# A graph layer on one core: degrees by one-hot products, split fills, and a subtraction moved from GpSimd to VectorE

**Profile.** The page is one execution under the profiler, slowest core; times in us unless marked ns, Lnnn a source line. Parts: engine busy times, 40 slices in busy tenths (PEclk is TensorE's granted clock), DMA queues, the critical chain, the costliest instruction groups (busy, mean ns, idle before and its releaser), DMA issues.

```text
span 3259.0 us, 37340 instructions
## 1 busy us (share of the span) xinstructions
PE 2822.3 (87%) x11661; PEld 1988.3 (61%) x11661; DVE 1994.3 (61%) x3497; ACT 1072.1 (33%) x1730; POOL 1374.9 (42%) x1145
## 2 busy tenths in 40 slices
PE   4289898988399994899899999999999899999998
PEld 3166676665266663566566666666666566666666
DVE  4378888787289986555556555555545555555542
ACT  1066666665122222222223222323322223322222
POOL 1079898888266765222232222232222132222131
PEclk7599999999699996899999999999999999999999
DMA  9844444443799982010001110001110001110100
GB/s 376 312 115 104 90 103 96 97 101 65 155 227 236 236 205 82 16 38 26 26 26 38 38 38 26 26 25 38 38 38 25 25 25 38 38 38 25 33 6 26
DMA packets 186681, 270.07 MB, mean 83 GB/s; under 512 B 64998, under 2 KB 65126, under 8 KB 186456
## 3 DMA queue, kind: packets, MB, share of 16 engines
q1 hardware_dynamic: 124632, 206.02, 22.5%
q0 software_dynamic: 51456, 41.69, 7.1%
q10 hardware_dynamic: 10496, 21.30, 1.8%
HBM read 164.35 MB, written 104.36 MB: 82 GB/s over the span
## 4 chain that ended last, share of the span: by engine, by line
PE 50%; DVE 7%; issue 3%; ACT 0%; DVEq 0%
PE bank L110 12%; PE bank L111 11%; PE bank L112 11%; PE bank L1566 9%; PE bank L1558 3%; PE bank L1550 2%; PE bank L1489 2%; DVE w_v L1813 1%; DVE gates L1773 1%; DVE z L1825 1%; DVE zn_lo L1728 1%; DVE rest L1778 1%; PE bank L1540 1%; DVE place L1769 1%; DVE parts L1777 0%
## 5 line engine op out<-in xcount | busy, mean ns | idle before, releaser
L1458 POOL TENSOR_TENSOR halves<-hid,halves 128x500 fp32r<-128x500 f32 x160 | 200.4, 1252 | 928.1 <-ACT halves L1676 928.1
L1820 DVE TENSOR_TENSOR hid<-hid,bank 128x500 f32<-128x500 f32 x160 | 108.0, 675 | 421.3 <-PE bank L1550 421.3
L110 PE MATMUL bank<-w_lo,halves 128*125 128x512 f32 (+1 forms) x720 | 344.7, 479 | 0.0
L1676 ACT ACTIVATE halves<-hid 128x500 fp32r<-128x500 f32 x160 | 99.3, 621 | 700.4 <-DVE hid L1820 700.4
L1566 PE MATMUL bank<-kvp,qz 128*125 128x512 f32 x640 | 298.6, 609 | 6.5 <-DVE qz L1790 4.2
L110 PE MATMUL bank<-x_lo,w_hi 128*128 128x500 f32 (+1 forms) x720 | 291.9, 405 | 1.9 <-DVE x_lo L1735 1.9
L111 PE MATMUL bank<-x_hi,w_lo 128*128 128x500 f32 (+1 forms) x720 | 288.5, 401 | 0.0
L112 PE MATMUL bank<-x_hi,w_hi 128*128 128x500 f32 (+1 forms) x720 | 287.7, 400 | 0.0
L111 PE MATMUL bank<-w_hi,halves 128*125 128x512 f32 (+1 forms) x720 | 283.5, 394 | 0.0
L112 PE MATMUL bank<-w_hi,halves 128*125 128x512 f32 (+1 forms) x720 | 283.4, 394 | 0.0
L1788 DVE RECIPROCAL rden<-bank 128x500 f32<-128x500 f32 x80 | 262.6, 3283 | 31.0 <-PE bank L1558 31.0
(11 more groups left out here) (334 smaller groups left out, 6930.6 us busy)
## 6 DMA issues: line engine op xcount, KB each, us to landing
agg<-zeros SPq DMA_DIRECT2D x16, 1300.0 KB, 16.3
agg<-zeros ACTq DMA_DIRECT2D x16, 1300.0 KB, 16.0
mean<-agg SPq DMA_DIRECT2D x20, 910.0 KB
xn<-in_x SPq DMA_DIRECT2D x20, 896.0 KB
u<-in_x SPq DMA_DIRECT2D x20, 896.0 KB
u_dram<-u SPq DMA_DIRECT2D x20, 896.0 KB
w_proj<-in_x SPq DMA_DIRECT2D x20, 896.0 KB
z<-u_dram SPq DMA_DIRECT2D x20, 896.0 KB
```

The lines of the kernel that those rows point to most:

```text
L110: pe.matmul(out, weights[0], moving[1], start=first, stop=False)
L1458: pool.tensor_tensor(gated_lo[0:rows, n % 2, :], whole, gated_hi[0:rows, n % 2, :].bitcast(F32), ALU.subtract).then_inc(s_gl, 1)
L1820: dve.tensor_tensor(hid[:, n % 2, :], hid[:, n % 2, :], bank[6][:, 0:G], ALU.mult).then_inc(s_hm, 1)
```

**Starting point.**

- time, median of 3 runs: 3264.13 us (3261.7 to 3266.51)
- profiled execution: 3260.78 us, span 3259.0 us
- PE / PEld busy: 87% / 61%
- DVE / POOL / ACT busy: 61% / 42% / 33%
- first stage and fills (to the edge stage's first normalisation): 0 to 161 us
- edge stage: 161 to 840 us
- conv stage: about 865 to 1210 us
- in 480 to 560 us: PE, POOL, DVE busy: 73.0, 72.1, 66.2 of 80 us
- in 1040 to 1120 us: PE, DVE, POOL busy: 77.0, 72.0, 55.9 of 80 us

**Computes.**

```python
xn = _layernorm(x, axis=-1)
msg = batchnorm(xn)[src]
agg = segment_sum(msg, dst, num_segments=N)
deg = segment_sum(ones(E), dst, num_segments=N)
agg = agg / maximum(deg, 1.0)[:, None]
conv_out = relu(agg @ W_conv + b_conv)
...
k_phi = elu(k) + 1.0
kv = k_phi.T @ v
```

**Modification.** The degrees no longer travel with the sums. In the first stage VectorE splits each destination into a tile number and a row within it, GpSimd makes two one-hot rows of them for each of the 80 tiles of edges (in batches of 16, two buffers that lie in w_proj and w_conv), and TensorE multiplies them into an 80 by 125 table of degrees, which is turned and inverted once. The rows of agg shrink to 512 columns, and the loads and additions of count columns go. Eleven of the 16 fills of the first table stay in the first stage; five come behind the first loads of x in the edge stage. ScalarE waits for these loads before it issues the 16 fills of the second table. The loads of w_v, w_proj and w_conv move to the end of the edge stage. The subtraction for the low half of x moves from GpSimd to VectorE, between phi_min and phi_sum. The comparison of destinations no longer writes a count.

```diff
+ZERO_FIRST = 11
...
-                    sp.dma_start(w_v[:, :, :], qkv[:, :, 2 * D:3 * D]).then_inc(s_wv, 16)
-                    sp.dma_start(w_proj[:, :, :], a["L0_mix_w_proj"].rearrange("(c p) n -> p c n", p=P)).then_inc(s_wv, 16)
-                    sp.dma_start(w_conv[:, :, :], a["L0_gnn_W_conv"].rearrange("(c p) n -> p c n", p=P)).then_inc(s_wv, 16)
...
-                    for k in range(ZERO_DMAS):
-                        sp.dma_start(agg_z[k], zeros[:, :, :].broadcast_to([P, 5, AGG_W])).then_inc(s_zeroed[0], 16)
+                    for k in range(ZERO_FIRST):
+                        sp.dma_start(agg_z[k], zeros[:, :, :].broadcast_to([P, 5, D])).then_inc(s_zeroed[0], 16)
...
+                    pool.wait_ge(s_place, 1)
+                    for b in range(NT // BATCH):
+                        wait(pool, s_deg, b - 1)
+                        for n in range(BATCH):
+                            k = slice(b * BATCH + n, b * BATCH + n + 1)
+                            pool.tensor_scalar(in_tile[b % 2][0:R, n, :], tile_no[0:R, :], dst_tile[0:R, k], None, ALU.is_equal)
+                            i = pool.tensor_scalar(in_row[b % 2][0:R, n, :], row_no[0:R, :], dst_row[0:R, k], None, ALU.is_equal)
+                        i.then_inc(s_hot, 1)
...
                     pe.matmul(bank[4][:, :], delta_sel[:, :], att_out[:, :], start=True, stop=True).then_inc(s_att, 1)
 
+                    for b in range(NT // BATCH):
+                        pe.wait_ge(s_hot, b + 1)
+                        for n in range(BATCH):
+                            m = pe.matmul(bank[5][0:NT, 0:R], in_tile[b % 2][0:R, n, :], in_row[b % 2][0:R, n, :],
+                                          start=(b + n == 0), stop=(b == NT // BATCH - 1 and n == BATCH - 1))
+                        m.then_inc(s_deg, 1)
+                    pe.wait_ge(s_deg_in, 1)
+                    pe.transpose(bank[6][0:R, 0:NT], deg_in[:, :], ident[0:NT, 0:NT]).then_inc(s_deg_t, 1)
...
+                    dve.wait_ge(s_deg, NT // BATCH)
+                    dve.tensor_copy(deg_in[:, :], bank[5][0:NT, 0:R]).then_inc(s_deg_in, 1)
+                    dve.wait_ge(s_deg_t, 1)
+                    dve.tensor_scalar(deg_has[0:R, :], bank[6][0:R, 0:NT], 1.0, None, ALU.min)
+                    ch.link(dve.tensor_scalar(deg_rec[0:R, :], bank[6][0:R, 0:NT], 1.0, None, ALU.max))
+                    ch.link(dve.reciprocal(deg_rec[0:R, :], deg_rec[0:R, :]))
...
                         dma_rows(sp, xn[par][0:R], x_g[s], s_x[par])
+                        if isinstance(s, int) and s == 1:
+                            agg_z = agg[0].rearrange("(p k r) w -> k p r w", p=P, r=5)
+                            for k in range(ZERO_FIRST, ZERO_DMAS):
+                                sp.dma_start(agg_z[k], zeros[:, :, :].broadcast_to([P, 5, D])).then_inc(s_zeroed[0], 16)
...
-                            now_s, now_par, c = tile_at(s, par, j, 1)
-                            if live(now_s):
-                                x_low(now_s, now_par, c)
                             if live(behind):
                                 key_sum(behind, b)
...
-                        act.activation(sums[0:R, c, D:D + 1], count[par][0:R, c:c + 1], ACT.Copy)
-                        act.activation(sums[0:R, c, 0:D], bank[5][0:R, :], ACT.Copy).then_inc(s_ec, 1)
+                        act.activation(sums[0:R, c, :], bank[5][0:R, :], ACT.Copy).then_inc(s_ec, 1)
...
+                    for k in range(2):
+                        act.wait_ge(s_x[k], 32)
                     for k in range(ZERO_DMAS):
-                        act.dma_start(agg_z[k], zeros[:, :, :].broadcast_to([P, 5, AGG_W])).then_inc(s_zeroed[1], 16)
-                    act.wait_ge(s_ch, 1)
+                        act.dma_start(agg_z[k], zeros[:, :, :].broadcast_to([P, 5, D])).then_inc(s_zeroed[1], 16)
                     stream(act, step)
...
                             if live(s):
                                 phi_min(s, j)
+                            now_s, now_par, c = tile_at(s, par, j, 1)
+                            if live(now_s):
+                                x_low(now_s, now_par, c)
+                            if live(s):
                                 same_rows(ch, s, par, j)
                                 phi_sum(s, j)
...
-                        dma_rows(sp, count_b[par][0:R], agg_g[1][s][:, :, D:AGG_W], s_agg[par])
...
-                            pool.tensor_tensor(mean[par][0:R, c, D:AGG_W], mean[par][0:R, c, D:AGG_W], count_b[par][0:R, c, :], ALU.add)
...
-                        ch.link(dve.tensor_scalar(deg[0:R, 0, :], mean[par][0:R, :, D], 1.0, None, ALU.max))
-                        ch.link(dve.reciprocal(deg[0:R, 1, :], deg[0:R, 0, :]))
```

More of the change, by code:

```diff
@@ L22 @@
 SPRAY = 112
-AGG_W = 520
 AGG_ROWS = 10240
 ZERO_DMAS = AGG_ROWS // (P * 5)
+ZERO_FIRST = 11
+ROUND = 12582912.0
 LN_EPS = 1e-5
@@ L131, in gps_layer_kernel @@
     out_g = out.rearrange("(s c p) d -> s p c d", c=C, p=R)
-    agg = [nc.dram_tensor(f"agg{k}", [AGG_ROWS, AGG_W], F32, kind="Internal").ap() for k in range(2)]
+    agg = [nc.dram_tensor(f"agg{k}", [AGG_ROWS, D], F32, kind="Internal").ap() for k in range(2)]
     agg_g = [k[0:N, :].rearrange("(s c p) d -> s p c d", c=C, p=R) for k in agg]
@@ L168, in gps_layer_kernel @@
         block_mask = sb(mid, "block_mask", [P, P])
+        deg_rec = sb(mid, "deg_rec", [P, NT])
+        deg_has = sb(mid, "deg_has", [P, NT])
         first = ExitStack()
@@ L176, in gps_layer_kernel @@
         dst_rows = sb(first, "dst_rows", [P, E], I32)
-        zeros = sb(first, "zeros", [P, 1, AGG_W])
+        zeros = sb(first, "zeros", [P, 1, D])
         s_dst = sem("s_dst")
@@ L187, in gps_layer_kernel @@
             node_no = sb(st, "node_no", [P, 1])
+            tile_no = sb(st, "tile_no", [P, NT])
+            row_no = sb(st, "row_no", [P, R])
+            dst_tile = sb(st, "dst_tile", [P, NT])
+            dst_row = sb(st, "dst_row", [P, NT])
+            deg_in = idx_f[:, 0, :]
             before = sb(st, "before", [P, R], BF16)
@@ L197, in gps_layer_kernel @@
             halves_of_w = w_qk[:, :, :].rearrange("p c n -> p (c n)").bitcast(BF16)
+            room = [w[:, :, :].rearrange("p c n -> p (c n)").bitcast(BF16) for w in (w_proj, w_conv)]
+            in_tile = [w[:, 0:BATCH * NT].rearrange("p (t e) -> p t e", t=BATCH) for w in room]
+            in_row = [w[:, BATCH * NT:BATCH * (NT + R)].rearrange("p (t e) -> p t e", t=BATCH) for w in room]
             match, earlier = [halves_of_w[:, k * BATCH * R:(k + 1) * BATCH * R].rearrange("p (t e) -> p t e", t=BATCH)
@@ L229, in gps_layer_kernel @@
             s_dup = sem("s_dup")
+            s_place = sem("s_place")
+            s_hot = sem("s_hot")
+            s_deg = sem("s_deg")
+            s_deg_in = sem("s_deg_in")
+            s_deg_t = sem("s_deg_t")
             s_att_in = sem("s_att_in")
@@ L286, in _ @@
                     ch.link(pool.memset(block_mask[64:P, 64:P], 1.0))
+                    ch.link(pool.iota(tile_no[:, :], pattern=[[1, NT]], base=0, channel_multiplier=0,
+                                      allow_small_or_imprecise_dtypes=True))
+                    ch.link(pool.iota(row_no[:, :], pattern=[[1, R]], base=0, channel_multiplier=0,
+                                      allow_small_or_imprecise_dtypes=True))
                     ch.link(pool.iota(node_no[:, :], pattern=[[0, 1]], base=N, channel_multiplier=1,
@@ L445, in _ @@
                     dve.tensor_scalar(spare[0:R, :], dst_f[0:R, :], -1.0, node_no[0:R, 0:1], ALU.mult, ALU.add).then_inc(s_dup, 1)
+                    ch.link(dve.tensor_scalar(dst_tile[0:R, :], dst_f[0:R, :], 1.0 / R, -0.496, ALU.mult, ALU.add))
+                    ch.link(dve.tensor_scalar(dst_tile[0:R, :], dst_tile[0:R, :], ROUND, None, ALU.add))
+                    ch.link(dve.tensor_scalar(dst_tile[0:R, :], dst_tile[0:R, :], -ROUND, None, ALU.add))
+                    dve.scalar_tensor_tensor(dst_row[0:R, :], dst_tile[0:R, :], -float(R), dst_f[0:R, :], ALU.mult, ALU.add).then_inc(s_place, 1)
                     dve.wait_ge(s_att_in, 16 * 7)
@@ L519, in gps_layer_kernel @@
             same = [sb(st, f"same{i}", [P, C, R]) for i in range(2)]
-            count = [sb(st, f"count{i}", [P, C]) for i in range(2)]
-            sums = sb(st, "sums", [P, C, AGG_W])
+            sums = sb(st, "sums", [P, C, D])
             ph = sb(st, "ph", [P, 2, D])
@@ L569, in load @@
                         dma_rows(sp, xn[par][0:R], x_g[s], s_x[par])
+                        if isinstance(s, int) and s == 1:
+                            agg_z = agg[0].rearrange("(p k r) w -> k p r w", p=P, r=5)
+                            for k in range(ZERO_FIRST, ZERO_DMAS):
+                                sp.dma_start(agg_z[k], zeros[:, :, :].broadcast_to([P, 5, D])).then_inc(s_zeroed[0], 16)
+                        if isinstance(s, int) and s == NG - 1:
```

(45 more changed lines are left out.)

**Forecast.** The prediction took GpSimd and TensorE to share the bound in the edge stage, with TensorE nearly full in the conv stage. 62 us gained against 51 lost at the start gave 3253 us, range 3212 to 3292.

**Effect.** Run time went up by 1.7%.

The changed kernel takes 3319.1 us (median; 3318.3 to 3321.15), the kernel before 3264.75 us in the same comparison: a ratio of 1.0168 (95% interval 1.0151 to 1.0186), 54 us slower. The profiled execution has a span of 3316.6 us against 3259.0.

A forecast was written before the change was run, and what follows sets the result against it.

The forecast's parts named there:

- The start: First stage: three of five one-hot batches, 96 GpSimd operations at 0.28 us, start only behind TensorE's last attention product: 27 us.
- The 4 us for the turn and the reciprocal: End of the first stage: turning the table of degrees and inverting it adds 4 us.
- The fills: Behind the first stage: five more fills and the loads of x enter ScalarE's fill-issuing stretch, about 12 us more.
- GpSimd holding VectorE off in the attention chain: First stage: the first two one-hot batches may delay VectorE in the attention chain, 8 us more.
- the case for the slower side: Attention chain: 64 GpSimd operations at 343 ns hold VectorE off, some 20 us more, about 3285 us; chance of slower 0.36.
- The edge stage: Low half of x on VectorE gives GpSimd slack; most of TensorE's wait goes: 2.7 us a group, 54 us over 20.
- The conv stage: Conv stage loses VectorE's 1.04 us and four small GpSimd additions a group; with TensorE nearly full, 8 us gained.

**Why the prediction was wrong.**

The forecast was 3253 us: 62 us gained (54 in the edge stage, 8 in the conv stage) against 51 lost at the start. Measured: 3319.1 us, about 20 gained (13.7 between the start of the edge stage and its end, 0.9 and 5.8 behind it) and 71 lost. Of the 69 us between the forecast gain of 11 us and the loss of 57.6 us in the profiled execution, 40 are edge-stage gain that did not come, 20 the longer start and 7 the feed-forward part. The main cause of the slowdown itself is the start: the first stage ended at 161.3 us instead of 109.9, and the fills and loads behind it took 70.6 us instead of 51.0.

- **The start, right in kind, too small.** The forecast had three of five batches of one-hots begin only behind the attention's last product; the trace shows GpSimd idle for 43 us and then 96 operations from 107.5 to 157.3 us. The term was mis-sized: 0.28 us an operation was taken, 27 us in all, below the nearest row (343 ns for an operation with two inputs on eight columns); they took 0.52 us each, 49.8 us. The 4 us for the turn and the reciprocal were right (157.3 to 161.3). With two more buffers and earlier products the first stage ended at 137.5 us, so the wait behind the attention cost 24 us; the other 28 are the one-hot work itself, which beside VectorE's search takes 104 us.
- **The fills, right in kind, too small.** 12 us were forecast for five fills and the loads of x moved into ScalarE's stretch, 19.6 measured. With all fills of the first table back in the first stage, where the DMA engines idled for 92 us, ScalarE's issue took 45.2 instead of 57.65 us: 12.4 us were the five fills. The rest is mainly that ScalarE now begins only when the loads of x have landed, 12.9 us after VectorE's last instruction; before, it issued at once. (In that kernel the wait was 13.0 us, and 5.4 us came back because the issue then took less than the 50.7 us before.)
- **GpSimd holding VectorE off in the attention chain** (8 us forecast, 20 more in the case for the slower side): nothing. The chain's last product began 0.6 us earlier than before. It was the other way round where both ran at once: VectorE's long operations held GpSimd. The sum of that slower case was off too: 62 us gained against 77 lost is 3279 us, and about 3285 was written.
- **The edge stage: the step that failed.** "With the low half of x on VectorE, hidden behind the exponential, GpSimd gets slack and I expect most of that wait to go": 2.7 us a group were forecast, TensorE's wait fell by 1.0 (3.2 to 2.2) and a group by 0.8 (79 tiles at 7.66 instead of 7.86 us). The subtraction is not hidden. It has both operands in SBUF and waits for GpSimd's operations on 512 columns, as the small product in the statistics chain did before: 1.44 us on average where it takes 0.68 alone, up to 3.5 in the 16 of 52 tiles where one was running or about to. The stall moved from one chain to another, and there the high half of phi and GpSimd's next operation wait for it (ScalarE waits 1.6 us a tile for phi's second half, 0.3 before; its wait for phi's first half fell from 1.6 to 0.8). With the comparison keeping its sum, the move and the rest of the change brought 0.10 us a tile (7.86 to 7.76), no more than kernels with the same edge stage differ by (7.60 to 7.69).
- **What the forecast did not see at all: the comparison without its sum.** Dropping the count looked like two instructions less. Alone in the kernel before it cost 0.48 us a tile, 7.86 to 8.34, because the comparison then waits for GpSimd: 1.57 us instead of 0.41. Of 47 comparisons 20 were held, each to 0.1 us behind the end of a GpSimd operation on 512 columns; with the sum none of 50 was, though 16 came about as close. In the changed kernel the comparison behind the subtraction waits less (0.88 us), and putting the sum back gained nothing (7.76 us a tile). So the move, worth little where the comparison keeps its sum, also covers a loss that another part of the change would have made: with the subtraction back on GpSimd a tile took 8.38 us.
- **The conv stage**: 8 us forecast, 5.8 and 0.9 measured.
- **The feed-forward part** was 7.1 us longer in the profiled execution, with the same work. It was 2010 to 2019 us in five variants of the changed kernel and 2023 us in the kernel before with only the comparison altered, so it is not put down to the change. It follows the clock granted to TensorE: 0.953 on average before and 0.950 after, and length times granted clock is 1913 us in both. Why the clock varies stays open.

What VectorE and GpSimd do to each other here is what the Trainium skill states in "SBUF — State Buffer", section "Who interferes with whom": the two share one pair of SBUF ports, a VectorE instruction with two SBUF inputs contends with a GpSimd instruction that reads SBUF, and an instruction with a scalar can enter modes that take the pair, but not "the form that also writes out its accumulator". The traces agree on each: the subtraction took 0.68 us alone and up to 3.5 beside GpSimd, and beside GpSimd the comparison took at most 0.34 us with its sum and up to 3.6 without.

**What to carry to other kernels.**

Before a side computation is added to a stage, count its operations at the price of the nearest measured one and look at where its consumer stands in program order: a producer with two buffers stops after two batches if the consumer's engine is busy with something else. An instruction that moves from GpSimd to VectorE keeps waiting for GpSimd if both its operands lie in SBUF; place it by what is behind it in VectorE's order, not by what gap it fills. Put behind the second half of phi, the subtraction made a tile 0.37 us longer (8.03 instead of 7.66), for the comparison then took its place beside GpSimd. And removing an unused output can change an instruction's form and make it wait for another engine: time the smaller form before counting it as a gain.

**What the runs showed of the hardware.**

- A GpSimd comparison with a scalar took 0.47 us for 80 columns and 0.60 us for 125 (back to back 0.52 on average): 45 columns more cost 0.13 us, so that, as an estimate from these two, about half of the 0.47 us does not depend on the columns.
- A VectorE comparison of 125 int32 columns without its sum took 0.28 us undisturbed and 0.83 to 1.80 us on average in the six kernels where it ran beside GpSimd; with its sum it took 0.33 and 0.08 us, and never more, in both kernels that kept it, though 16 of 50 and 14 of 51 began while a GpSimd operation on 512 columns ran or at most 0.61 us before one.
- A VectorE subtraction of two SBUF operands was held until 0.56 us after the end of such a GpSimd operation, the comparison without its sum until 0.1 us after, also when VectorE's instruction had begun before GpSimd's record does (up to 0.90 us for the subtraction, 0.61 for the comparison).
- GpSimd's operations of 0.48 us were held up to 4.58 us by VectorE's operations of 2.2 to 2.4 us, while VectorE's small ones ran between GpSimd's 0.5 us operations almost without loss: the attention chain kept its times beside 64 of them.
